# Convolution blocks of 64 tokens on 64x64 tiles, two-part taps, and units spread over projections and experts

## What was changed

Convolution blocks have 64 tokens. A unit is now one group of 128 channels with all 512 tokens of the quarter (8 blocks), for k0 or k1; a quarter has 16 units. The transform matrices are 64x64, stored twice (on both halves of the partitions). A transform is eight matmuls of 64x64 weights with 256 columns, in two rounds of four tile positions: the tile row is the half of the partitions read, the tile column the half written. The 128 taps are split into two parts of 64, each with a spectrum of its own, so each spectrum is multiplied with two (`mul` in two halves of four multiplications, 512 elements each), and `combine` adds the second part's product of the block before. All of x2 is now projected untransposed, and the units of k1 are transposed afterwards: `turn_y` on TensorE (four transposes), `y_turned` on ScalarE. Carried spectra go out and come in on ScalarE's queue (`spill`, `carry`). `unit_slots` and `pieces` give each unit's places: in a common count of slots (one product, or one expert step, each) they start in the projections (the first quarter: every two and a half products from slot 12; the others: every three products from slot 8, and the last four in the experts, every four steps). The experts' 32 steps follow behind both halves of the projections. Projections and encoder use banks 0 and 1 alternately and share banks 2 and 3; the experts have three banks for the first layer and bank 3 for the second. Of the weight sums, two stay at the start of the first quarter, two move behind its convolution and two into the first encoder.

```diff
+def unit_slots(first):
+    if first:
+        return [12 + (5 * u) // 2 for u in range(UNITS)]
+    return [8 + 3 * u for u in range(12)] + [44, 48, 52, 56]
+def pieces(first, slot):
+    at_ = unit_slots(first)
+    ends = ({UNITS - 2: 51, UNITS - 1: 53} if first else {UNITS - 2: 60, UNITS - 1: 63})
+    back = [at_[u + 2] - 1 for u in range(UNITS - 2)] + [ends[UNITS - 2], ends[UNITS - 1]]
...
     # order of weights: experts behind both halves
-            if f >= 0:
-                out += [(w, f, 2 * h + i, 0, 0) for i in range(2) for w in ("we1", "we2")]
+        if f >= 0:
+            out += [(w, f, i, 0, 0) for i in range(4) for w in ("we1", "we2")]
...
     # SyncE, expert weights and gates
+            elif f >= 0:
+                gates_in(f, 0)
+                gates_in(f, 1)
+            if f >= 0:
+                for i in range(4):
+                    load(("we1", f, i, 0, 0))
+                    load(("we2", f, i, 0, 0))
+                    if i >= 2:
+                        gates_in(f, i)
...
     # TensorE
-            bank = pb[3 * bset + BANK_OF[pr]]
+            flow = kind in PROJ or kind == "enc"
+            bank = pb[FLOW_BANK.get(pr, bset) if flow else 3 * bset + BANK_OF[pr]]
...
-            pe.matmul(pb[4][:, :], F_R, src, start=True, stop=True)
-            pe.matmul(pb[5][:, :], F_I, src, start=True, stop=True).then_inc(*up("fwd", a, h, u))
+            if u:
+                pe.wait_ge(*at("mul", a, u - 1, 1))
...
+            for comp, F in enumerate((F_R, F_I)):
+                for c in range(2):
+                    for r in range(2):
+                        mm = pe.matmul(pb[6 + r][64 * c:64 * c + 64, comp * 256:(comp + 1) * 256],
+                                       F[64 * r:64 * r + 64, :], channels(src, u, c)[64 * r:64 * r + 64],
+                                       start=True, stop=True, tile_position=(64 * r, 64 * c), skip_group_check=True)
+            mm.then_inc(*up("fwd", a, u))
...
+        def inverse(a, u):
+            pe.wait_ge(*at("w", a, u))
...
+            for comp, G in enumerate((G_R, G_I)):
+                for c in range(2):
+                    for r in range(2):
+                        w = spectrum(u)[64 * c:64 * c + 64, r:8:2, 128 + 64 * comp:192 + 64 * comp]
+                        mm = pe.matmul(pb[4 + c][64 * r:64 * r + 64, 0:256], G[64 * c:64 * c + 64, :], w,
+                                       start=(comp == 0), stop=(comp == 1), tile_position=(64 * c, 64 * r),
+                                       skip_group_check=True)
+            mm.then_inc(*up("inv", a, u))
+        def turn_y(a, u):
+            h, q = u // 8, u % 4
+            pe.wait_ge(*at("gate", a, u))
+            for t in range(NTQ):
+                mm = pe.transpose(pb[4][:, t * 128:(t + 1) * 128],
+                                  x2_of(h)[:, t * 512 + q * 128:][:, 0:128], IDENT)
+            mm.then_inc(*up("tpy", a, u))
...
-            if n >= 2:
-                pe.wait_ge(*at("relu", f, n - 2))
+            if f + 1 < NQ and n:
+                pe.wait_ge(*at("relu", f, n - 1, 0))
+            elif n >= 2:
+                pe.wait_ge(*at("relu", f, n - 2, 1))
...
+                for n in range(34):
+                    if n < 32:
+                        first_layer(f, n)
+                    if n >= 2:
+                        second_layer(f, n - 2)
+                    if a < NQ:
+                        conv(a, 42 + n)
...
     # VectorE
+        def mul(a, u, half):
+            if half == 0:
+                dv.wait_ge(*at("fwd", a, u))
+                if u >= 2:
+                    dv.wait_ge(*at("inv", a, u - 2))
+                    if a + 1 < NQ:
+                        dv.wait_ge(*at("spill%d" % (u % 2), a, u - 2))
...
+            if u:
+                dv.wait_ge(*at("sum", a, u - 1, half))
+            to, q = spectrum(u), cross(half)
+            hr, hi = (ksp_unit(u, half, comp) for comp in range(2))
+            for r in range(2):
+                z = pb[6 + r].rearrange("p (c t x) -> p c t x", c=2, t=4)
+                p_to = to[:, 1 + r:9:2, 128 * half:128 * half + 128].rearrange("p t (c x) -> p c t x", c=2)
+                q_to = q[:, :, r:8:2, :]
+                dv.tensor_tensor(p_to, z, hr, Alu.mult)
+                mult = dv.tensor_tensor(q_to, z, hi, Alu.mult)
+            mult.then_inc(*up("mul", a, u, half))
...
     # ScalarE
+        def y_turned(a, u):
...
+            ac.wait_ge(*at("tpy", a, u))
+            ac.copy(to, part(pb[4])).then_inc(*up("yt", a, u))
+        def spill(a, u):
+            ac.wait_ge(*at("w", a, u))
+            ac.dma_start(zcar[u], spectrum(u)[:, 8, :]).then_inc(*dma("spill%d" % (u % 2), a, u))
...
+            ac.dma_start(spectrum(u)[:, 0, :], zcar[u]).then_inc(*dma("carry%d" % (u % 2), a, u))
...
+                for slot in range(56):
+                    h, n = divmod(slot, 24)
+                    if h < 2 and n % 8 == 7:
+                        i = n // 8
+                        if h == 0:
+                            if i:
+                                ac.wait_ge(*every("tw_out%d" % QUADS[SUMMED[i - 1]]))
+                            blocks_in(ac, i)
+                            if i < 2:
+                                sums_out(ac, i)
                         ac.wait_ge(*at("tw", PROJ[i], h))
                         quad = QUADS[PROJ[i], h, 0]
                         for m in range(4):
                             ac.dma_start(tw[4 * quad + m], staging(m)).then_inc(*dma("tw_out%d" % quad, m))
+                    conv(0, slot)
+                ac.wait_ge(*at("mm", "x2", 0, 1, (1, 1), 1))
+                blocks_in(ac, 3)
...
     # GpSimd
+        def combine(a, u):
+            z = spectrum(u)
+            for half in range(2):
+                now = z[:, 1:9, 128 * half:128 * half + 128]
+                q = cross(half)
+                gp.wait_ge(*at("mul", a, u, half))
+                gp.tensor_tensor(now[:, :, 0:64], now[:, :, 0:64], q[:, 1], Alu.subtract)
+                gp.tensor_tensor(now[:, :, 64:128], now[:, :, 64:128], q[:, 0], Alu.add).then_inc(*up("sum", a, u, half))
+            if a:
+                gp.wait_ge(*at("carry%d" % (u % 2), a, u))
             gp.drain()
+            k = 0 if a else 1
+            gp.tensor_tensor(z[:, 1 + k:9, 0:128], z[:, 1 + k:9, 0:128], z[:, k:8, 128:256], Alu.add)
+            gp.drain()
+            gp.tensor_tensor(z[:, 0:8, 128:192], z[:, 1:9, 0:64], z[:, 0:8, 64:128], Alu.add)
+            gp.tensor_tensor(z[:, 0:8, 192:256], z[:, 1:9, 64:128], z[:, 0:8, 0:64], Alu.subtract
+                             ).then_inc(*up("w", a, u))
```

687 lines of the change are left out of this document (330 added, 357 removed).

## What the kernel has to compute

```
attn(x):  xn = layernorm(x);  v, x1, x2 = split(xn @ W_in + b_in)     # 1024 -> 3 x 1024
          y = fft_conv(v, k0) * x1                                     # causal, 128 taps per channel, along the tokens
          y = fft_conv(y, k1) * x2
          return x + (y @ W_out + b_out)
ffn(x):   s = sigmoid(x @ enc_W + enc_b)                               # 1024 -> 2048
          cont = s @ s2c_W + s2c_b                                     # 2048 -> 64
          gates = top-2 of 8, normalised, of softmax(tanh(cont @ rW1 + rb1) @ rW2 + rb2)
          o = sum over 8 experts of gates_e * (relu(cont @ We1_e + be1_e) @ We2_e + be2_e)   # 64 -> 1024 -> 64
          m = sigmoid(o @ c2s_W + c2s_b)                               # 64 -> 2048
          return layernorm(sigmoid(m @ dec_W + dec_b))                 # 2048 -> 1024
```

## Baseline

| | us |
|---|---|
| median of the two runs shown | 2683.73 |
| the two runs | 2500.74 and 2866.72 |
| profiled execution, its own time | 2509.92 |
| its span on the slowest core (core 0), first to last instruction | 2508.4 |
| spans of the eight cores | 2479.2 to 2508.4 |
| mean granted TensorE clock of core 0 and core 7 | 0.935 and 0.948 |

### Its profile

How to read it: one execution, slowest core, us unless ns; L and a number is a source line. 1 busy time by engine, 2 the same in 40 slices (tenths; PEclk the granted TensorE clock), 3 DMA queues, 4 the chain that set the end, 5 groups by cost and what they waited for, 6 DMA issues and landing times.

```text
span 2508.4 us, 28104 instructions; the slowest of 8 cores (2479.2 to 2508.4 us)
## 1 busy us (share of the span) xinstructions
PE 2328.9 (93%) x9928; PEld 1690.8 (67%) x9928; DVE 732.9 (29%) x1238; ACT 496.8 (20%) x781; POOL 714.8 (28%) x576
## 2 busy tenths in 40 slices
PE   6999896999999999999999999999999999978793
PEld 5776575778384678878384678778384788752283
DVE  3334434112323441222423441232423341210002
ACT  1000003320202230440302230430302220324302
POOL 3236633130504340220504340220604340220114
PEclk9888777889999999999999999999999999988797
DMA  8775744865254456565253456555153445524142
GB/s 159 197 214 171 231 151 151 277 199 166 72 157 129 130 180 193 160 158 153 68 168 118 148 170 192 162 152 151 60 162 106 159 164 173 158 60 105 43 156 43
DMA packets 238695, 374.11 MB, mean 149 GB/s; under 512 B 53552, under 2 KB 178240, under 8 KB 238560
## 3 DMA queue, kind: packets, MB, share of 16 engines
q1 hardware_dynamic: 209216, 309.96, 40.6%
q10 hardware_dynamic: 24720, 47.59, 6.1%
q0 software_dynamic: 4624, 14.77, 3.4%
HBM read 315.58 MB, written 56.69 MB: 148 GB/s over the span
## 4 chain that ended last, share of the span: by engine, by line
PE 76%; DMA 6%; DVE 4%; POOLq 3%; POOL 3%; ACT 2%; issue 2%; ACTq 2%; DVEq 1%; SPq 0%
PE pb L577 33%; PE pb L572 20%; PE pb L733 5%; PE pb L719 5%; DMA s_g<-L_ffn_enc_W 2%; PE pb L687 2%; DMA tw<-s_hb 2%; PE pb L688 2%; PE pb L751 2%; PE pb L642 1%; PE pb L700 1%; PE pb L704 1%; POOLq L1567 1%; POOLq L1528 1%; PE pb L701 1%
## 5 line engine op out<-in xcount | busy, mean ns | idle before, releaser
L577 PE MATMUL pb<-s_ring,s_m 128*128 128x256 f32 x3136 | 694.8, 383 | 1.7 <-ACT s_m L1372 1.7
L577 PEld LDWEIGHTS pb<-s_ring,s_m 128*128 128x128 f32 x3136 | 598.6, 192 | 93.8 <-issue 12.4
L572 PE MATMUL pb<-s_r,s_ring 128*128 128x256 f32 x1792 | 421.4, 395 | 5.1 <-ACT s_abc L1338 3.7
L572 PEld LDWEIGHTS pb<-s_r,s_ring 128*128 128x128 f32 x1792 | 348.7, 197 | 69.2 <-issue 20.7
L1364 ACT ACTIVATE s_hb<-pb,s_be 128x512 f32<-128x512 f32 x256 | 161.4, 685 | 685.6 <-PE pb L719 685.6
L1527 POOL TENSOR_TENSOR s_st<-s_st,s_half 128x1 f32<-128x1 f32 (+1 forms) x80 | 59.0, 738 | 755.0 <-DVE s_st L992 754.9
L1537 POOL TENSOR_TENSOR s_cv<-s_cv 128x512 f32<-128x512 f32 x64 | 84.2, 1315 | 583.4 <-DVE s_cv L1047 583.2
L577 PE MATMUL pb<-s_ring,s_r 128*128 128x256 f32 x896 | 212.9, 397 | 0.0
L577 PEld LDWEIGHTS pb<-s_ring,s_r 128*128 128x128 f32 x896 | 175.0, 198 | 46.5 <-issue 22.1
L1316 ACT ACTIVATE s_u<-s_u,s_st 128x1024 f32<-128x1024 f32 x68 | 83.1, 1237 | 416.3 <-issue 264.5
L719 PE MATMUL pb<-s_cont,s_ring 64*128 64x512 f32 x512 | 146.2, 655 | 19.7 <-DMA s_ring<-L_ffn_We 19.7
(11 more groups left out here) (154 smaller groups left out, 2263.0 us busy)
## 6 DMA issues: line engine op xcount, KB each, us to landing
s_ring<-tw SPq DMA_DIRECT2D x232, 512.0 KB, 3.8
s_ring<-L_attn_W_in SPq DMA_DIRECT2D x78, 512.0 KB, 6.4
s_ring<-L_ffn_enc_W SPq DMA_DIRECT2D x48, 512.0 KB, 4.4
s_ring<-L_ffn_dec_W SPq DMA_DIRECT2D x48, 512.0 KB, 3.9
s_ring<-L_ffn_We SPq DMA_DIRECT2D x32, 512.0 KB, 4.2
s_cv<-x SPq DMA_DIRECT2D x28, 512.0 KB, 8.9
s_ring<-L_attn_W_out SPq DMA_DIRECT2D x24, 512.0 KB, 7.3
s_u<-x SPq DMA_DIRECT2D x20, 512.0 KB, 4.7
```

What stands on the lines that cost most here:

```text
L572: mm = pe.matmul(bank[:, c * 256:(c + 1) * 256], w[:, kc * 256 + c * 128:kc * 256 + c * 128 + 128], a[:, ka * 256:(ka + 1) * 256], start=f ...
L577: mm = pe.matmul(bank[:, c * 256:(c + 1) * 256], a[:, ka * 256 + c * 128:ka * 256 + c * 128 + 128], w[:, kc * 256:(kc + 1) * 256], start=f ...
```

## On the chip

Faster: a run takes 3.3% less time than it did.

The changed kernel takes 2425.85 us (median of 11 executions), the kernel before 2511.49 (median of 10): a ratio of 0.967, 95% interval 0.964 to 0.970. Ratios are taken over the undisturbed executions of both kernels alone (here their means are 2506.8 and 2423.8), and a median beside them can lie above them, since in some executions of either kernel the cores of a die are granted a lower clock. The change brought 83 us where 57 were forecast. The profiled execution took 2420.49 us, its slowest core (3) 2418.9.

A forecast was written before the change was run, and what follows sets the result against it. TensorE's own work was taken to bound the middle periods. Savings of 43 us there, 3 in the first period and 11 in the last experts, 57 off 2509.9, gave 2452 us; range 2405 to 2565, the forecast's own 2430 to 2475.

The forecast's parts named there:

- the transform: Middle periods: four tiles overlap in full, so a transform takes 1.16 us on TensorE instead of 1.79 to 1.91.
- The turns: Middle periods: four new transposes for each of 8 units, 0.9 us per unit on TensorE.
- The waits: Middle periods: first layers of the experts wait for the first ReLU on some 22 steps, 2 us lost per period.
- The stall of the first inverse: Start of the first period: TensorE waits 11 us for the first spectrum, ready at 121 us.
- -14: First projections: cheaper transforms and spectrum steps and 9 us less of convolution waits, together 14 us less, before start stalls.
- The tail: End of the first period's convolution, 42.3 us before: 33 us forecast, 9 less, give or take some 5.
- the spill of unit 13: Tail: unit 15's multiplication waits for it behind the last weight writes, some 3.5 us, then 12.7 to land.
- Last experts: Last token block: third pair's weights requested before later gates are waited for, 11 us less; first weights' wait stays.
- The clock: First period: granted clock of 0.84 taken over unchanged; a changed early clock would mislead most.
- Dependent starts: Rival: late spectra and evictions cost 6 us more per middle period and 15 in the first, 2485 us; 20%.
- Two by two: Rival: tiles overlap only two by two, so a transform takes 2.0 us, 2553 us in all; 15%.
- GpSimd as the bound: Rival: GpSimd's additions over short runs decide from 12.8 us per unit; at 15.3, about 2612 us; 13%.

The follow-up runs named there:

- experiment 3: Kernel before, with the second of the two products of each transform left out: ratio 0.964, 2402 us.
- experiment 4: Changed kernel with one more GpSimd multiplication of 512 elements, behind a drain, in each half of a unit: ratio 0.991.
- experiment 2: Changed kernel with another order of the eight products of a forward transform: ratio 0.967.
- experiment 7: Kernel before, with the last experts' later weights requested before SyncE waits for the gates that follow: last stretch 372.5 us in the mean, where it was 383.2.
- second profile: A further profile of the changed kernel, and of experiment 8's, when both were timed on one chip: ratios 0.970 and 0.968.
- experiment 8: Changed kernel with the last experts' weights requested before SyncE waits for the first gates: ratio 0.968.
- Experiment 9: Changed kernel with two of GpSimd's four additions per unit made by VectorE in the first period: output product begins at 303 to 316 us.
- experiment 10: Changed kernel with two GpSimd sums per unit on VectorE and spills on GpSimd's queue, both in the first period, and experiment 8's edit: ratio 0.972.
- experiment 6: Changed kernel with the first period's spills issued from GpSimd's queue and the second weight sum put behind the first two units: ratio 0.971.

## Review

### Why the prediction was right, and where its steps missed

**Middle periods, the transform.** 1.16 us was put, 1.23 measured between products and 1.02 among the experts. The four tiles overlap in full, as taken from the pairs of the earlier trace rows. The rule of the Trainium skill that I weighed (TensorE: Matmul & The Clock Gate, Part 3: Packing small matmuls: a weight load overlaps running products only when it goes to another row group) would have given 2.0 by my estimate, and this case's trace disagrees: no transform took that, and all sixteen weight loads of the one at 1306.63, two of its four tiles in each row group, are over in 0.64 us while its products run for 1.09.

**The turns were mis-sized.** Forecast 7.2 us per middle period, measured 4 x 0.44 + 4 x 0.58 = 4.1: I took the four transposes of a unit for the eight records of the earlier trace rows, which are eight transposes. With the transforms (22 at 1.23 and 10 at 1.02: 37.3) the new work is 41.3 where I put 44.3, so TensorE saves 19.3 us by these prices, and 18.8 by its busy time at the same clock.

**The waits had the wrong sign.** I took a loss of 2 us per period. TensorE's idle time went from 12.0 to 10.3 in the second and from 10.9 to 10.3 in the third. The waits of the middle period in the changed kernel, core 3:

```profile
PE pb L631 <- DVE s_abc L1021: 2.2, 2, 1.1
PE pb L787 <- ACT s_hb L1420: 2.2, 2, 1.3
```

The first layers do wait for the first ReLU, 2.2 us in all as I had it, but only twice and not on 22 steps; and the forwards' waits for VectorE (2.3 and 1.6 in the kernel before) went, which I had not looked for. Together: 14.3 forecast, 20.5 and 19.2 in the second and third period at the same clock. That is 11 us of the miss in these two.

**First period: the total near, the terms not.** The stall of the first inverse is at 121 us as I worked out, with 9 us for 11 (121.15, 8.96 for GpSimd), and the next wait is indeed VectorE's for the first spill, 11.2 us at 135.3. But the "-14" for projections assumed TensorE as the bound; experiment 3 shows that at full clock cheaper transforms give nothing, and experiment 4 that GpSimd's unit counts instead (2.4 us more per unit, and the output product begins at 328 us in the mean of the cores at full clock, 18 later than in experiment 2 on the same chip). In the first projections TensorE's idle time rose by 7.9 us (12.7 to 20.6), near the 9 of my terms, but its busy time fell by 11.3 (252.95 to 241.70) where they made 2.4; the two cores had the 0.81 clock at different times, and how much of this is the change is open. The tail was 37.9, not 33, and the step that missed is the spill of unit 13. VectorE's and ScalarE's timelines, core 3:

```profile
306.16 0.69 DVE L1112 TENSOR_TENSOR s_cv<-pb,s_ksp 128x512 f32<-128x512 f32 x1 [9.86 <-DMA zcar<-s_cv]
...
291.91 0.64 ACTq L1445 DMA_DIRECT2D zcar<-s_cv  x1
```

The spill was issued at 291.91, 6.9 us into the tail, and let VectorE go on at 306.16: 21.2 us where I had 3.5 + 12.7. The rest came as put: 4.8 for the multiplications, 7.6 for the sums and 4.3 until the output product (4.8, 7.5 and 4 in my sum). -7.7 came out for -3, so the total is near by errors that cancel.

**Last experts.** 11 forecast, 9 measured, by the mechanism named, which alone gives 10.7 (experiment 7); the first wait stayed, as said.

**The clock was the unnamed part.** I took the 0.84 of the first period over unchanged and said that another clock would mislead most. In the first profiles the 0.81 clock is granted for 291 to 448 us on every core of before, and for 285 to 293 on six of the changed kernel's and not at all on cores 4 and 5. The cores that never had it compare the kernels at the same clock. Spans, kernel of experiment 7 (before with 9 us less at the end), cores 0, 1, 4, 5:

```profile
core 0: 2448.5 us, clock 0.969
core 1: 2439.7 us, clock 0.971
...
core 4: 2448.7 us, clock 0.969
core 5: 2440.3 us, clock 0.970
```

and the changed kernel, second profile:

```profile
core 0: 2387.3 us, clock 0.963
core 1: 2394.7 us, clock 0.962
...
core 4: 2382.1 us, clock 0.964
core 5: 2395.2 us, clock 0.962
```

The means are 2444.3 + 9 and 2389.8, 63.5 us apart. But these are four cores each, of one execution each, on two chips. On the chip of the second profile both kernels ran many times, and there the cores with a mean granted clock of 0.962 or more have 2458.9 us (44 cores of the kernel before) and 2387.2 (24 of the changed): **72 us at the same clock**, against 57 forecast; on the chip of experiment 2 its kernel has 70. By stretches only the 63.5 can be divided, as means of the eight cores: 3.3 until the output product, -1.5 for it, 15 in the first middle period (566.0 to 551.0), 20.9 and 18.5 in the others, 7 at the end. So the middle periods brought 54 where I had put 43. Of the 89.5 us between the two first spans some 18 are no saving of work: the clock, and the spread between cores. Whether the change itself shortens the time at 0.81 is open: on single cores the changed kernel had 0, 132 to 161 and 285 to 293 us of it in its two profiles, the kernel of experiment 7 had 0, 150 to 157 and 317 to 324. The ratio is the same within its interval on both chips, 0.967 and 0.970.

**The rivals.** Dependent starts (2485): they exist in the first period and are absent from the middle ones. Two by two (2553): ruled out. GpSimd as the bound: not reached, but its threshold was wrong, 10.3 to 10.9 us per unit among the experts and not 12.8; I gave it 13% with an imagined margin of 25%, and the true one was 3 to 8%. That it did not come true owes something to luck.

### What to carry to other kernels

Where TensorE is busy 98% of a stretch at full clock, a change is worth its own instructions' time there, nearly to the us (28.4 for 28, 13.5 for 14). For the engine that feeds it, work out the bound where its work lies densest and not over the period: margins of a mean hide those of a burst. In a stretch with idle time in it, a relieved engine hands the wait to the next one in the chain, and a DMA moved to the engine that bounds it costs that engine more than its issue.

### What the runs showed of the hardware that I had not expected

**Two orders of the tiles cost the same.** Eight fp32 products of 64x64 tiles with 256 columns take 1.02 to 1.03 us in either order (experiment 2); others were not tried.

**A stall costs more than its length.** TensorE behind the first stall, kernel of experiment 8 in its second profile, core 0:

```profile
117.01 1.98 PE L754 MATMUL pb<-s_cv,s_cons 64*64 64x256 f32 x16 [14.04 <-POOL s_cv L1651]
118.92 5.51 PE L652 MATMUL pb<-s_ring,s_m 128*128 128x256 f32 x16
124.36 1.09 PE L737 MATMUL pb<-s_m,s_cons 64*64 64x256 f32 x16
```

The transform takes 1.91 us for 1.03 and the product 5.44 for 3.65: 2.7 us on top of the 14, at a lower granted clock: the stretch has 0.62 (1.00 would be 2.4 GHz, so part of it at 1.2), by the row of the same core:

```profile
117.00:124.30 7.30, 7.29 (x32) 5.09 (x32) 0.76 (x2) 0.00 (x0) 7.00 (x6) 0.62 1.05 389
```

**VectorE and GpSimd slow each other** where both read and write SBUF alone (the working memory on the chip, beside PSUM). Experiment 9, core 1, VectorE's sum twice, and GpSimd's additions:

```profile
99.28 2.64 DVE L1117 TENSOR_TENSOR s_cv<-s_cv 128x512 f32<-128x512 f32 x1
...
120.09 0.69 DVE L1117 TENSOR_TENSOR s_cv<-s_cv 128x512 f32<-128x512 f32 x1
```

```profile
116.50 2.25 POOL L1656 TENSOR_TENSOR s_cv<-s_cv 128x512 f32<-128x512 f32 x1
118.71 1.27 POOL L1648 TENSOR_TENSOR s_cv<-s_cv 128x512 f32<-128x512 f32 x1
```

VectorE's sum takes 0.69 us at 120.09, when GpSimd waits, and 2.64 at 99.28, beside GpSimd's weight sum; GpSimd's addition takes 2.25 at 116.50, beside an addition of VectorE's (L1079, 116.11 to 117.6), and 1.27 at 118.71, beside its multiplications. These read PSUM on one side and keep 0.68 throughout, which fits that doubling them cost the middle periods nothing.

**A drain on GpSimd behind a DMA that it issued** took 2.0 us in the mean and 7.3 at most (31.5 in 16, experiment 10), and 1.1 in the mean in experiment 6 (18.1 in 16), against 0.16 without.
